# The order of each engine's list in a decoder layer kernel is put together anew

## The edit

The four lists of `ORDER`, `FIRST` and `LAST` are replaced; no step's body, no wait, no buffer and no lag of a family changes. In TensorE's turn the list now begins and ends elsewhere (at `hw2-1`, behind `hs4`), the step `hw2` stands right behind `hs4`, `hs3` stands ahead of `ht4` and `hw1`, `m23b` stands between `k5` and `k5b`, `q3` between `f51` and `f52`, and `q5b` ahead of `f11a`. In VectorE's turn `f7` and `q6` stand ahead of `f10a`, the two roundings and two copies (`f10a f10b f12a f12b`) follow each other, and `m2`, `q2` and `f4` are moved.

```diff
@@ -366,54 +366,59 @@
 
 
         ORDER = {
-            "pe": ("ht9-1 hw3-1 m18b-1 ht10-1 m19-1 k3 ht11-1 hw4-1 hw5-1 hr-1 m21a-1 m21b-1 hb-1 m23a-1 m23b-1 o2a "
-                   "o2b k5 k5b k11 k11b k9 f3 q3 f50 f51 f52 f53 q5 f11a q5b f11b f13a f13b m3 q9 m5 mx0 hs0 mx1 "
-                   "mx2 mx3 ht0 mx4 mx5 hs1 m9a ht1 m9b hs2 ht2 m12 hw0 ht3 m13d ht4 hw1 hs3 m15a ht5 m13 m14 ht6 "
-                   "m15b hs4 ht7 hw2 m18a ht8 hs5").split(),
-            "act": ("he11-1 hg1-1 hc10-1 hc11-1 hg2-1 m21a-1 m22a-1 k4 m22b-1 m21b-1 k7 k12a k8 k12b k10 q4 f50 f51 "
-                    "k10c f52 f53 f9a f9b q7 q8 m4 q10 ma0 ma1 he0 ma2 ma3 m7 he1 mh0 ma4 mh1 hc0 ma5 mh2 he2 he3 "
-                    "hc1 m10a mh3 hc2 m10b mh4 he4 m13 hc3 he5 md0 hc4 mh5 md1 hg0 m16a he6 hc5 he7 hc6 m16b md2 "
-                    "md3 hc7 he8 he9 hc8 hc9 he10").split(),
-            "dve": ("mi4-1 mi5-1 hx3-1 m14-1 m17a-1 m15-1 k0-1 hx4-1 m17b-1 m16-1 k2-1 hx5-1 m19a-1 m20b-1 m20a-1 "
-                    "m19b-1 hd-1 m20c-1 m20d-1 hm-1 hu0-1 hu1-1 m22-1 hu2-1 m0 o3 m24-1 f0 k6 q0 k7 k8 f2 q2 f4 k10 "
-                    "f50 f2s f51 f6 f52 f53 f10a f7 q6 f12a f10b q7 f12b q8 m2 f14 q10 q10c m6 hx0 m7 m8 hx1 mi0 "
-                    "m10 m11 mi1 hx2 m11a mi2 m11b mi3").split(),
-            "pool": ("m1-4 k7-4 q6-4 q7-4 m11-4 m12-4 m18a-4 m18-4 m3-4 q2-4 k1-4 m18b-4 m22-4 f1-3 k6-3 q1-3").split(),
+            "pe": ("hw2-1 m15b-1 m18a-1 ht8-1 hs5-1 ht9-1 m18b-1 hw3-1 ht10-1 m19-1 ht11-1 hw4-1 hw5-1 hr-1 m21a-1 "
+                   "k3 hb-1 m23a-1 m21b-1 o2a o2b k5 m23b-1 k5b k11 k11b k9 f3 f50 f51 q3 f52 f53 q5 q5b f11a f11b "
+                   "f13a f13b m3 q9 m5 mx0 hs0 mx1 mx2 mx3 ht0 mx4 mx5 hs1 m9a ht1 m9b hs2 m12 ht2 hw0 ht3 m13d hs3 "
+                   "ht4 hw1 ht5 m15a m13 ht6 m14 ht7 hs4").split(),
+            "act": ("hc8-1 hc9-1 he10-1 he11-1 hc10-1 hg1-1 hc11-1 m21a-1 hg2-1 m22a-1 m22b-1 m21b-1 k4 k7 k12a k8 "
+                    "k12b k10 k10c f50 f51 q4 f52 f53 f9a f9b q7 q8 m4 q10 ma0 ma1 he0 ma2 m7 ma3 he1 ma4 mh0 mh1 "
+                    "mh2 ma5 hc0 he2 he3 mh3 m10a m10b hc1 mh4 hc2 mh5 he4 he5 md0 hc3 m13 md1 hc4 he6 hc5 he7 m16a "
+                    "hc6 md2 hg0 md3 hc7 he8 he9 m16b").split(),
+            "dve": ("hx1-1 m10-1 m11-1 m11a-1 hx2-1 mi0-1 m11b-1 mi1-1 mi2-1 mi3-1 hx3-1 mi4-1 mi5-1 m14-1 m15-1 "
+                    "m17a-1 hx4-1 m16-1 m17b-1 m19a-1 hx5-1 m20b-1 k2-1 m19b-1 m20a-1 m20c-1 m20d-1 hd-1 hm-1 m0 "
+                    "hu0-1 hu1-1 hu2-1 m22-1 k0 o3 f0 k6 m24-1 q0 k7 k8 f2 f4 k10 q2 m2 f50 f2s f51 f6 f52 f53 f7 "
+                    "q6 f10a f10b f12a f12b q7 f14 q8 q10 q10c m6 hx0 m7 m8").split(),
+            "pool": ("m18b-11 q7-17 k7-13 m12-12 m18-18 q6-16 m18a-13 q2-12 q1-15 m3-7 k6-10 f1-9 m11-7 k1-17 "
+                     "m22-11 m1-6").split(),
         }
 
         LAGS = {"m": 0, "k": 1, "k0": 0, "k1": 0, "k2": 0, "q": 1, "h": 1, "o": 2, "f": 2}
         MOST = 2
 
         FIRST = {
-            "pe": ("m3 m5 k3 mx0 mx1 mx2 mx3 k5 mx4 mx5 k5b m9a m12 m9b m13d m15a m15b m13 m14 m18a k9 w3 m19 m18b "
+            "pe": ("m3 m5 mx0 mx1 k3 mx2 mx3 mx4 mx5 k5 m9a m9b k5b m12 m13d m15a m13 m14 w3 m15b m18a k9 m19 m18b "
                    "m21a m21b m23a m23b k11 q3 q5 q5b q9 k11b").split(),
...
         }
 
         LAST = {
-            "pe": ("hw3@6 ht9@6 m18b@7 m19@7 ht10@6 ht11@6 hw4@6 hw5@6 hr@6 k3@7 m21a@7 hb@6 m23a@7 m21b@7 o2a@6 "
-                   "o2b@6 m23b@7 k5@7 k5b@7 k11@7 k11b@7 k9@7 f3@6 q3@7 f50@6 f51@6 f52@6 q5@7 q5b@7 q9@7 f53@6 "
-                   "hs0@7 ht0@7 hs1@7 ht1@7 hs2@7 ht2@7 f11a@6 ht3@7 hw0@7 hs3@7 ht4@7 ht5@7 hw1@7 hs4@7 ht6@7 "
-                   "ht7@7 hw2@7 ht8@7 hs5@7 ht9@7 hw3@7 f11b@6 ht10@7 ht11@7 hw4@7 hw5@7 hr@7 hb@7 f13a@6 f13b@6 "
-                   "o2a@7 o2b@7 f3@7 f50@7 f51@7 f52@7 f53@7 f11a@7 f11b@7 f13a@7 f13b@7").split(),
...
+            "pe": ("hw2@6 m18a@7 m15b@7 ht8@6 hs5@6 ht9@6 hw3@6 m19@7 ht10@6 m18b@7 ht11@6 hw4@6 hw5@6 hr@6 k3@7 "
+                   "m21a@7 hb@6 m21b@7 m23a@7 m23b@7 o2a@6 o2b@6 k5@7 k5b@7 k11@7 k11b@7 k9@7 q3@7 q5@7 q5b@7 f3@6 "
+                   "f50@6 q9@7 f51@6 hs0@7 hs1@7 ht0@7 f52@6 ht1@7 f53@6 hs2@7 ht2@7 ht3@7 hw0@7 hs3@7 ht4@7 hw1@7 "
+                   "ht5@7 hs4@7 ht6@7 hw2@7 ht7@7 f11a@6 hs5@7 ht8@7 f13a@6 ht9@7 hw3@7 f11b@6 ht10@7 ht11@7 hw4@7 "
+                   "hw5@7 hr@7 hb@7 f13b@6 o2a@7 o2b@7 f3@7 f50@7 f51@7 f52@7 f53@7 f11a@7 f11b@7 f13a@7 f13b@7").split(),
...
         }
 
         def turns(eng, order, first, last, steps):
```

More of the change, by code:

```diff
@@ L387, in decoder_layer @@
         FIRST = {
-            "pe": ("m3 m5 k3 mx0 mx1 mx2 mx3 k5 mx4 mx5 k5b m9a m12 m9b m13d m15a m15b m13 m14 m18a k9 w3 m19 m18b "
+            "pe": ("m3 m5 mx0 mx1 k3 mx2 mx3 mx4 mx5 k5 m9a m9b k5b m12 m13d m15a m13 m14 w3 m15b m18a k9 m19 m18b "
                    "m21a m21b m23a m23b k11 q3 q5 q5b q9 k11b").split(),
[L390 to L394, removed]
+            "act": ("m4 ma0 ma1 ma2 m7 k4 mh0 ma3 ma4 mh1 ma5 mh2 w0 w1 m10a w2 mh3 m13 m10b mh4 md0 k7 mh5 m16a "
+                    "md1 k8 md2 md3 m16b k10 k10c m21a m22a m21b w7 m22b w8 q4 w9 k12a q7 q8 q10 k12b").split(),
+            "dve": ("m0 m2 k0 m6 k2 m7 m8 m10 m11 k6 m11a mi0 mi1 k7 mi2 m11b mi3 k8 mi4 mi5 m17a m14 m15 w3 m16 "
+                    "m17b m19a w4 m20a m20b m19b m20c m20d k10 m22 w5 m24 q0 q2 w6 q6 q7 q8 q10 q10c").split(),
+            "pool": ("m1 m3 k1 m11 k6 m12 k7 m18a m18 m18b m22 q1 q6 q7 q2").split(),
         }
         LAST = {
[4 rows of a table removed]
-                   "o2a@7 o2b@7 f3@7 f50@7 f51@7 f52@7 f53@7 f11a@7 f11b@7 f13a@7 f13b@7").split(),
[3 rows of a table removed]
-                    "f9b@6 hc9@7 he10@7 he11@7 hc10@7 hg1@7 hc11@7 hg2@7 f50@7 f51@7 f52@7 f53@7 f9a@7 f9b@7").split(),
[4 rows of a table removed]
-                    "f0@7 f2@7 f4@7 f2s@7 f50@7 f51@7 f6@7 f52@7 f53@7 f7@7 f10a@7 f10b@7 f12a@7 f12b@7 f14@7").split(),
[4 rows of a table removed]
-                     "f1@7").split(),
[4 rows of a table added]
+                   "hw5@7 hr@7 hb@7 f13b@6 o2a@7 o2b@7 f3@7 f50@7 f51@7 f52@7 f53@7 f11a@7 f11b@7 f13a@7 f13b@7").split(),
[4 rows of a table added]
+                    "f9a@7 f9b@7").split(),
[5 rows of a table added]
+                    "f51@7 f6@7 f52@7 f53@7 f7@7 f10a@7 f10b@7 f12a@7 f12b@7 f14@7").split(),
[6 rows of a table added]
+                     "m18a@7 m18@7 m18b@7 m22@7 f1@6 q1@7 k6@7 q2@7 k7@7 q6@7 q7@7 f1@7").split(),
         }
```

## What the kernel has to compute

```python
x = x + (n(x) + mamba2(n(x)))        # n = layer norm; in_proj, conv of 4 taps, silu,
                                     # 8 heads, state 128, gate, rms norm, out_proj
x = x + xattn(n(x), ctx)             # 12 heads of 64; q and k layer-normed over 768
#   sim = q @ k.T ; attn = softmax(sim) ; out = attn @ v ; out @ Wo + bo
x = x + ffn(n(x))                    # q8(x) @ ternary(w_gate), q8(x) @ ternary(w_up),
#   h = relu(g)**2 * u ; q8(h) @ ternary(w_down)
```

## Where the time went without the edit

| what | value |
|---|---|
| time, median of 3 runs | 726.84 us (726.4 to 727.82) |
| the profiled execution's own time | 725.12 us |
| its span in the trace | 723.1 us |
| mean granted clock of TensorE | 0.976 |
| TensorE matmul busy | 631.1 us (87%) |
| VectorE busy | 513.5 us (71%) |
| ScalarE busy | 409.0 us (57%) |
| GpSimd busy | 137.9 us (19%) |

### One profiled run, no edit

How to read it: one execution, slowest core, us unless ns; L and a number is a source line. 1 busy time by engine, 2 the same in 40 slices (tenths; PEclk the granted TensorE clock), 3 DMA queues, 4 the chain that set the end, 5 groups by cost and what they waited for, 6 DMA issues and landing times.

```text
span 723.1 us, 10233 instructions
## 1 busy us (share of the span) xinstructions
PE 631.1 (87%) x3458; PEld 422.6 (58%) x3466; DVE 513.5 (71%) x1325; ACT 409.0 (57%) x1003; POOL 137.9 (19%) x142
## 2 busy tenths in 40 slices
PE   2967899979998899979999899989999899976755
PEld 2554657746675656746675566746675566744442
DVE  2876587679857887688847887688857796663445
ACT  1744486267736486266846487276845486265703
POOL 1241032101501024200501023400512022200000
PEclk9989999999999999999999999999999999998986
DMA  8400000000000001000000000000000000000000
GB/s 323 166 30 0 1 1 30 0 7 10 30 2 0 15 2 30 0 1 16 1 30 0 15 1 1 29 1 16 1 30 0 16 1 1 1 0 1 0 15 15
DMA packets 10851, 15.25 MB, mean 21 GB/s; under 512 B 688, under 2 KB 9264, under 8 KB 10800
## 3 DMA queue, kind: packets, MB, share of 16 engines
q1 hardware_dynamic: 10800, 14.61, 5.8%
HBM read 12.51 MB, written 2.10 MB: 20 GB/s over the span
## 4 chain that ended last, share of the span: by engine, by line
PE 55%; issue 18%; DVE 15%; ACT 5%; POOL 5%; DMA 1%; SPq 0%; POOLq 0%; DVEq 0%; ACTq 0%
PE bank L600 10%; PE bank L834 5%; PE bank L809 5%; PE bank L782 4%; PE bank L719 4%; PE bank L795 4%; PE bank L692 3%; PE bank L643 3%; PE bank L660 2%; PE bank L625 2%; DVE conv L1234 2%; PE bank L592 2%; PE bank L858 2%; PE bank L583 2%; POOL steps L515 2%
## 5 line engine op out<-in xcount | busy, mean ns | idle before, releaser
L1055 ACT ACTIVATE pbuf<-bank,negmax 128x256 f32<-128x256 f32 x192 | 89.2, 477 | 18.4 <-DVE negmax L1398 15.9
L1398 DVE TENSOR_REDUCE negmax<-bank 128x4 f32<-128x1024 f32 x48 | 58.7, 1223 | 35.8 <-PE bank L782 35.8
L1065 ACT ACTIVATE pbuf<-bank 128x512 f32<-128x512 f32 x96 | 58.0, 604 | 33.9 <-PE bank L795 33.8
L1234 DVE SCALAR_TENSOR_TENSOR conv<-bank,cols,conv 128x255 f32<-128x255 f32 (+1 forms) x144 | 64.2, 470 | 3.8 <-ACT conv L924 3.6
L795 PE MATMUL bank<-ident,pbuf 128*128 128x128 f32 x384 | 60.9, 281 | 6.7 <-ACT pbuf L1065 3.8
L795 PEld LDWEIGHTS bank<-ident,pbuf 128*128 128x128 f32 x384 | 43.5, 143 | 34.4 <-issue 28.1
L994 ACT ACTIVATE kn<-bank,k_shift,k_rstd 128x512 f32<-128x512 f32 x16 | 12.5, 779 | 87.3 <-DVE k_shift L1176 87.3
L782 PE MATMUL bank<-kT,qT 64*128 64x256 f32 x384 | 55.1, 406 | 3.2 <-ACT pbuf L1055 3.0
L515 POOL TENSOR_TENSOR steps<-upto,dta 128x1024 f32<-128x1024 f32 x16 | 32.8, 2064 | 130.2 <-DVE dta L1222 130.2
L809 PE MATMUL bank<-pbuf,vals 128*64 128x256 f32 x384 | 50.3, 390 | 0.0
L625 PE MATMUL bank<-xnT,w_in 128*128 128x256 f32 x192 | 48.5, 397 | 0.8
(11 more groups left out here) (208 smaller groups left out, 1341.6 us busy)
## 6 DMA issues: line engine op xcount, KB each, us to landing
x_sb<-in_x SPq DMA_DIRECT2D x8, 256.0 KB, 2.7
c_sb<-in_ctx SPq DMA_DIRECT2D x8, 256.0 KB, 3.0
out<-y_out SPq DMA_DIRECT2D x8, 256.0 KB, 2.2
w_in<-in_in_proj_t SPq DMA_DIRECT2D x1, 1288.0 KB, 7.0
pbuf<-in_w_gate_t SPq DMA_DIRECT2D x1, 1024.0 KB, 14.1
qbuf<-in_w_up_t SPq DMA_DIRECT2D x1, 1024.0 KB, 13.6
hid<-in_w_down_t SPq DMA_DIRECT2D x1, 1024.0 KB, 14.4
w_k<-in_wk SPq DMA_DIRECT2D x1, 768.0 KB, 8.7
```

The lines of the kernel that those rows point to most:

```text
L1055: last = act.activation(prob[:, n % 2, t, :], (C0, C1)[n % 2][:, t * TOKENS:(t + 1) * TOKENS], ACT.Exp, bias=negmax[:, n, t:t + 1], accum_ ...
L1065: act.activation(probT[:, n % 4, :, :], C2[:, :].rearrange("p (j t) -> p j t", j=NT), ACT.Copy).then_inc(probT_ready[0], 1)
L1234: dve.scalar_tensor_tensor(conv[:, m, back:TOKENS], (A2, A3, A0, A1, A2, A3)[m][:, 0:TOKENS - back], col("conv_w", m * TAPS + k), conv[:, ...
L1398: dve.tensor_reduce(negmax[:, 2 * p:2 * p + 2, :], C01[:, :, :].rearrange("p h (t j) -> p h t j", t=NT), op=ALU.max, axis=AX.X, negate=Tru ...
```

## On the chip

Run time stayed within half a per cent, up by 0.45%.

| what | before | after |
|---|---|---|
| time, median of 20 runs each | 726.40 us (724.68 to 728.55) | 730.86 us (725.97 to 732.12) |
| the profiled execution's own time | 725.12 us | 731.43 us |
| its span in the trace | 723.1 us | 729.4 us |
| mean granted clock of TensorE | 0.976 | 0.967 |
| TensorE matmul busy | 631.1 us | 638.2 us |

The ratio of after to before is 1.0045, with a 95% interval of 1.0027 to 1.0063: slower, by some 3 us of 726 by the ratio and by 4.5 us by the medians. The idle time of TensorE is almost the same; its busy time has grown by 7.1 us with no instruction more, and the granted clock is lower. The executions of the changed kernel fall into groups: four at 726.0 us with a mean clock of 0.976, five at 728.0 to 728.7 (0.966 to 0.973), eleven at 730.5 to 732.1 (0.967).

What follows compares the result with a forecast made beforehand. TensorE was taken to set the time, with only its idle time to be won: 727 us less 8 for the feed-forward stretch plus 3 for the heads' part and first and last element gives 722 us, range 714 to 731.

Steps and rivals of the forecast that it cites:

- At most the idle time is there to be won; the 79.36 us stay: Steady turns: TensorE busy 79.36 of 85 us at clock 1.00; only its idle time, about 5.6 us, could be won.
- Some 3.5 us instead of 4.9, 1.4 us a turn, in six turns 8 us: Feed-forward stretch: TensorE's idle time shrinks from 4.9 to some 3.5 us a turn, 8 us over six turns.
- the copy of fq: Feed-forward stretch: moving the xh transposes from behind the fq transposes uncovers VectorE's copy, opening a wait of about 0.6 us.
- the third gate product: Feed-forward stretch: the xh transposes (0.66 us) move into the 1.25 us wait here, leaving about 0.6 us.
- the two that should nearly vanish: Feed-forward stretch: waits of 1.13 and 0.55 us nearly vanish, while the first hidden transposes still wait an estimated 1.0 us.
- In the heads' part the fills just suffice: Heads' part: the row of steps is tighter, but summed the fills just suffice; 3 us allowed, shared with first and last element.
- the way to a slower time that I named: Seven turns each get two stalls of about 0.7 us at scores and probability transposes, feed-forward gain halves: 733 us; slower 0.26.
- 3 us off for first and last element: Heads' part shortfalls plus first and last element, whose lists change without a clear sign: 3 us taken off the gain.

## Review

### Why the prediction was wrong

I forecast 722 us, a gain; measured was a loss, 730.86 beside 726.40 us, ratio 1.0045 (1.0027 to 1.0063).

**The main cause of the loss** is one that the prediction didn't have. The new GpSimd list puts bulk operations (sums over 128x512, over 1.2 us each) beside the query statistics of the feed-forward stretch: xsum and xres in turn 3, xres alone in turn 5. VectorE's q_shift, a step of these statistics on one column that otherwise takes 0.15 us, takes 0.98 and 1.02 us there and ends with xres. TensorE waits 0.74 and 0.88 us longer, and behind that its granted clock falls from 1.00 to 0.50, for 6.8 and 3.4 us. Wait and fall together cost 4.0 and 2.3 us beside the undisturbed turn of 81.95 us. With only these operations moved elsewhere both falls were gone and the kernel took 726.71 us (ratio to the kernel before 1.0012, interval 1.0000 to 1.0023), so nearly all of the loss goes with them. With xres beside the statistics in each of six turns it took 744.63 us, with six falls of the clock. The Trainium skill, page "TensorE: Matmul & The Clock Gate", section "Part 1: The HAM clock gate", says that a block sets the clock by how busy TensorE has lately been; the traces agree in so far as each of these falls in the turns comes right behind longer waits. They also show that a longer wait does not always bring one: with the statistics moved ahead of the copies of hqT a wait of 1.67 us stood in six turns, and the clock fell in three.

**"At most the idle time is there to be won; the 79.36 us stay"** failed. TensorE was busy for 79.36 of 85 us in a stretch of the middle, at a granted clock of 1.00, and I took both as constant. The span grew by 6.3 us while idle time went from 92.0 to 91.2: the busy time grew by 7.1 us, mostly since the same matmuls ran for longer at the lower clock. Summed over slices of 1 us, the clock's shortfall from 1.00 is 23.9 us after and 17.6 before, and 5.1 us of it lie in the two falls in the turns.

**"Some 3.5 us instead of 4.9, 1.4 us a turn, in six turns 8 us"** failed, and this is the step on which the forecast of a gain stood: TensorE's waits in the feed-forward stretch were to shrink by that much. The waits that I had priced came to 4.17 us. For the copy of fq I estimated 0.6 and it was 0.74; at the third gate product 0.6, measured 0.78; at the hidden transposes 1.0, measured 1.24; ahead of the transposes of xn 1.2, measured 1.06; the two that should nearly vanish left 0.35 together. The wait that I missed is the 0.61 for the normed queries, behind the transposes of xn: the second query statistics stand behind both copies of hqT (the rounded hidden rows, transposed) in the new VectorE list, and ScalarE's norm came too late. I left 0.28 before and 0.29 after at the fourth gate product out of both sums. With it that makes 5.07 us in place of 5.15, and the stretch from the transposes of kn (the normed keys) to the first scores takes 23.00 us after and 23.04 before. With the new feed-forward order put alone into the kernel before it took 727.50 us, ratio 1.0019 (1.0003 to 1.0035): no gain.

**Why could the new order not win there?** In this stretch TensorE hands work to VectorE and back at each step. Two more edits, in the kernel with GpSimd's operations moved (726.71 us), show it. With half of VectorE's two size reductions left out, 0.53 us less each, every undisturbed turn was 0.71 us shorter and the kernel took 719.32 us. With the second query statistics moved ahead of the hqT copies the wait of 0.61 was gone, one of 0.35 became 1.67, and the kernel took 733.56 us. In the orders that were tried TensorE's idle time there came back at another place; that no order wins there is not shown.

**"In the heads' part the fills just suffice"** held. From the first scores to the next transposes of kn no wait of TensorE over 0.2 us stands in undisturbed turns, and this part took 58.94 us after (333.08 to 392.02) and 58.75 before (330.61 to 389.36). So the way to a slower time that I named, two stalls a turn at scores and probability transposes, did not come. The time that I gave for it, 733 us, is near the measured one by accident.

**"3 us off for first and last element"** (and for the heads' part): the start is 1.85 us shorter, of which 0.96 comes back in turn 1, where the clock is at its lower level from 81.0 to 84.6 us and was not before, and the end is 2.07 us longer. Together 1.2 us slower, less than the 3 us that I took off; no run took these apart.

### What to carry to other kernels

When an order of lists is changed, read the list of the least busy engine too: GpSimd is busy for 18% of the span, yet the place of two of its operations in two turns made the difference between 726.7 and 730.9 us, and with xres at a bad place in every turn it was 744.6. Before summing up what fills a wait, follow every engine's chain through the stretch to its last consumer, since a wait that is filled at one step can come back at the next. And where a nearly full TensorE has a stretch with several waits close together, price a longer wait there at more than its own length: here 0.9 us more of wait made a turn 2.3 to 4.2 us longer.

### What the runs showed of the hardware

- A GpSimd operation of 1.27 us on 128x512 held up a VectorE operation on one column, which took 1.02 us in place of 0.15, with both ends within 0.02 us of each other; seen in two turns and once in the start of the changed kernel, and provoked in six turns.
- The reverse as well: GpSimd's q_rstd, on one column too, took 1.16 us while VectorE rounded hq (two operations, 1.28 us), and 0.54 to 0.56 where it did not stand beside the two.
- TensorE's granted clock fell from 1.00 to 0.50 within a kernel whose TensorE was busy for 79.36 of 85 us in a middle stretch before the change, behind the waits shown above. While TensorE ran busy at the lower level it stayed there for 3.4 us in some turns and for 6.8 us in others. With xres beside the statistics in every turn, and the same waits ahead in each, the two took turns: 6.8, 3.4, 6.8, 3.4, 6.8 and 3.4 us. Why is open.
- So the time of one kernel has levels: of twenty executions of the changed kernel four had a mean clock of 0.976 and took 726.0 us, eleven took 730.5 to 732.1 at 0.967. Only one execution was traced, so the number of falls in the others is inferred from the mean clock alone.
